# Decays within a chunk: from 16-bit matmuls of differences to broadcast rows read back from memory

## What was changed

The running sums of the own chunk, heads by tokens, are written to memory in 32 bits. For each half of a group one DMA reads its eight rows back into all 128 partitions (512 KB). ScalarE computes relu(cs[j] - cs[i]) head by head in place, with the column of running sums as bias, then one exponential of minus that over 1024 columns. VectorE multiplies the eight heads in one instruction. The 16-bit parts, their masks and the matmuls are gone.

```diff
@@ job list of TensorE
-    for h in dec_at(k):
-        jobs += [("dec", 2 * h), ("dec", 2 * h + 1)]
-LAST_JOBS = [("turn", N_TILES - 2), ("dec", 2 * H2), ("dec", 2 * H2 + 1), ("prefix", PAIRS - 2), ...
+LAST_JOBS = [("turn", N_TILES - 2), ("prefix", PAIRS - 2), ...
@@ build
-    cs_parts = nc.dram_tensor("cs_parts", (PARTS, HEADS, P), BF16).ap()
+    cs_rows = nc.dram_tensor("cs_rows", (HEADS, P), F32).ap()
...
-        decay = sb("decay", [P, 2, 512])
+        decay = sb("decay", [P, 2, HALF_HEADS * P])
@@ SyncE
+            def load_cs(h):
+                if h >= 2:
+                    sp.wait_ge(mix_ready, h - 1)
+                sp.dma_start(decay[:, h % 2, :].rearrange("p (e t) -> p e t", e=HALF_HEADS),
+                             cs_rows[h * HALF_HEADS:(h + 1) * HALF_HEADS, :].partition_broadcast(P)).then_inc(cs_loaded[h % 2], 16)
...
-            sp.wait_ge(part_dve, 4)
-            sp.dma_start(cs_parts.rearrange("k h t -> h k t"), cs_bf[:, :, :]).then_inc(scratch_written, 16)
+            sp.wait_ge(csT_ready, 1)
+            sp.dma_start(cs_rows, csT[:, :]).then_inc(scratch_written, 16)
             sp.wait_ge(scratch_written, 16)
-            sp.wait_ge(copies_ready, 2)
-            for part in range(PARTS):
-                sp.dma_start(... cs_rows ... cs_parts[part] ...)
-            load_flat(0)
+            load_cs(0)
+            load_cs(1)
...
                 for h in half_at(k, 4):
                     load_gate(h + 1)
+                    if h + 2 < HALVES:
+                        load_cs(h + 2)
@@ GpSimd: memsets and selects of cs_rows and cs_flat gone; split_lo(2) follows split_lo(1) directly
@@ ScalarE
             def decays(h):
-                for i in (2 * h, 2 * h + 1):
-                    act.wait_ge(dec_done, i + 1)
-                    if h:
-                        act.wait_ge(mix_ready, i - 1)
-                    nc.scalar.activation(decay[:, i % 2, :], misc_bank[MISC_JOBS.index(("dec", i)) % 2][:, :], ACT.Exp,
-                                         scale=-1.0).then_inc(dec_ready, 1)
+                act.wait_ge(cs_loaded[h % 2], 16 * (h // 2 + 1))
+                act.wait_ge(ecs_ready, 1)
+                for e in range(HALF_HEADS):
+                    head, d = h * HALF_HEADS + e, decay[:, h % 2, e * P:e * P + P]
+                    ins = nc.scalar.activation(d, d, ACT.Relu, bias=cs[:, head:head + 1], scale=-1.0)
+                ins.then_inc(span_ready, 1)
+                act.wait_ge(span_ready, h + 1)
+                nc.scalar.activation(decay[:, h % 2, :], decay[:, h % 2, :], ACT.Exp, scale=-1.0).then_inc(dec_ready, 1)
...
-                nc.scalar.activation(cs_bf[:, 0, :], turn_bank[0][:, 0:P], ACT.Copy).then_inc(part_act, 1)
+                nc.scalar.activation(csT[:, :], turn_bank[0][:, 0:P], ACT.Copy).then_inc(csT_ready, 1)
                 act.wait_ge(cs_done, 1)
+                nc.scalar.activation(cs[:, :], turn_bank[1][:, 0:P], ACT.Copy)
@@ VectorE: copies of cs_rows and cs_flat, and the steps that split the sums in three parts, gone
             def mixes(h):
...
-                for i in (2 * h, 2 * h + 1):
-                    dve.wait_ge(dec_ready, i + 1)
-                    nc.vector.scalar_tensor_tensor(
-                        mix[:, i % 2, :]..., decay[:, i % 2, :]...,
-                        1.0, cb[:, h // 2 % 2, :].unsqueeze(1).to_broadcast([P, 4, P]), ALU.min, ALU.mult).then_inc(mix_ready, 1)
+                dve.wait_ge(dec_ready, h + 1)
+                nc.vector.scalar_tensor_tensor(
+                    flat(mix[:, :, :]).rearrange("p (h t) -> p h t", t=P), decay[:, h % 2, :]...,
+                    1.0, cb[:, h // 2 % 2, :].unsqueeze(1).to_broadcast([P, HALF_HEADS, P]), ALU.min, ALU.mult).then_inc(mix_ready, 1)
@@ TensorE
-            def decay_sums(i):
-
-                h, g = i // 2, i // 4
-                dst = misc("dec", i)
-                pe.wait_ge(rows_loaded, 16 * PARTS)
-                pe.wait_ge(flat_loaded, 16 * (g + 1))
-                n = 2 * (h % 2) + i % 2
-                nc.tensor.matmul(dst[:, :], cs_rows[:, g * P:g * P + P], cs_flat[:, n * 512:n * 512 + 512],
-                                 start=True, stop=True).then_inc(dec_done, 1)
```

More of the change, by code:

```diff
@@ L45 @@
 DT_ROW = C_ROW + GROUPS
[L46 to L49, removed]
 INTER = 1376
@@ L132 @@
 H1, H2 = HALVES - 2, HALVES - 1
-LAST_JOBS = [("turn", N_TILES - 2), ("dec", 2 * H2), ("dec", 2 * H2 + 1), ("prefix", PAIRS - 2), ("turn", N_TILES - 1),
+LAST_JOBS = [("turn", N_TILES - 2), ("prefix", PAIRS - 2), ("turn", N_TILES - 1),
              ("gate", H2), ("yt", H1), ("prefix", PAIRS - 1), ("diag", H2), ("out", H1), ("yt", H2), ("out", H2)]
@@ L212, in build @@
         par = sb("par", [P, GROUPS, PARAMS])
[L213 to L216, removed]
+        cs = sb("cs", [P, HEADS])
+        csT = sb("csT", [P, P])
         ident = sb("ident", [P, P])
@@ L226, in build @@
         dtw_slot = SPLIT_SLOTS - 1
-        a_row = cs_rest
+        a_row = csT
         x1_t = y_off
-        f_silu = decay[:, 0, :]
+        f_silu = decay[:, 0, 0:512]
         f_h = conv[:, 0:2, :].rearrange("p a b -> p (a b)")
@@ L260, in build @@
         scratch_written = sem("scratch_written")
-        rows_loaded = sem("rows_loaded")
-        flat_loaded = sem("flat_loaded")
+        cs_loaded = [sem(f"cs_loaded{i}") for i in range(2)]
         consts_step = sem("consts_step")
         consts_ready = sem("consts_ready")
-        first_ready = sem("first_ready")
-        copies_ready = sem("copies_ready")
         xsq_ready = sem("xsq_ready")
@@ L290, in build @@
         suffix_ready = sem("suffix_ready")
-        part_act = sem("part_act")
-        part_dve = sem("part_dve")
+        csT_ready = sem("csT_ready")
+        span_ready = sem("span_ready")
         whi_ready = sem("whi_ready")
@@ L312, in build @@
         prefix_done = sem("prefix_done")
-        dec_done = sem("dec_done")
         dec_ready = sem("dec_ready")
@@ L447, in _ @@
                 load_tile(n)
-            sp.wait_ge(part_dve, 4)
-            sp.dma_start(cs_parts.rearrange("k h t -> h k t"), cs_bf[:, :, :]).then_inc(scratch_written, 16)
+            sp.wait_ge(csT_ready, 1)
+            sp.dma_start(cs_rows, csT[:, :]).then_inc(scratch_written, 16)
             sp.wait_ge(scratch_written, 16)
-            sp.wait_ge(copies_ready, 2)
-            for part in range(PARTS):
-                sp.dma_start(
-                    cs_rows[part * GROUP_HEADS:(part + 1) * GROUP_HEADS, :].rearrange("h (g t) -> h g t", g=GROUPS),
-                    cs_parts[part].rearrange("(g h) t -> h g t", g=GROUPS)).then_inc(rows_loaded, 16)
-            load_flat(0)
+            load_cs(0)
+            load_cs(1)
             for k in range(N_TILES):
@@ L461, in _ @@
                     load_tile(k + 4)
-                for g in b_at(k, 3):
-                    if g:
-                        load_flat(g)
                 for h in half_at(k, 5):
@@ L498, in _ @@
             nc.gpsimd.memset(below[:, :], 1.0)
-            nc.gpsimd.memset(ones[:, :], 1.0)
-            nc.gpsimd.memset(cs_rows[:, 0:P], 0.0)
-            nc.gpsimd.memset(cs_flat[:, 0:P], 0.0).then_inc(consts_step, 1)
+            nc.gpsimd.memset(ones[:, :], 1.0).then_inc(consts_step, 1)
             pool.wait_ge(consts_step, 1)
@@ L508, in _ @@
                                     base=-1, pattern=[[-1, P]], channel_multiplier=1).then_inc(consts_ready, 1)
[L511 to L519, removed]
             for hf in range(2):
@@ L542, in _ @@
             split_lo(1)
[L544 to L551, removed]
+            split_lo(2)
             for hf in range(2):
@@ L847, in _ @@
                 for h in dec_at(k):
-                    if h == 0:
-                        act.wait_ge(sp_dve, SP_STEPS)
                     decays(h)
@@ L921, in _ @@
             halves = [slice(0, HALF), slice(HALF, TOKENS)]
[L922 to L926, removed]
             for hf, part in enumerate(halves):
@@ L968, in by_token, with tables @@
                         valid_cols[:, 4 * j:4 * j + 4].unsqueeze(2).to_broadcast([P, 4, HEADS]), ALU.mult).then_inc(tok_ready, 1)
-            def first_part():
+            def tables():
                 dve.wait_ge(tok_ready, 4)
[L973 to L983, removed]
                 dve.wait_ge(to_end_ready, 2)
@@ L1003, in cb_low @@
                     dve.wait_ge(prefix_done, 4 * (g - 1))
-                    dve.wait_ge(mix_ready, 4 * (g - 1))
+                    dve.wait_ge(mix_ready, 2 * (g - 1))
                 nc.vector.tensor_tensor(flat(cb_lo[:, g % 2, 0:4, :]), turn_bank[0][:, :],
@@ L1036, in mixes @@
                     dve.wait_ge(diag_done, h)
-                for i in (2 * h, 2 * h + 1):
-                    dve.wait_ge(dec_ready, i + 1)
-                    nc.vector.scalar_tensor_tensor(
-                        mix[:, i % 2, :].rearrange("p (h t) -> p h t", t=P), decay[:, i % 2, :].rearrange("p (h t) -> p h t", t=P),
```

(15 more changed lines are left out.)

## The program it belongs to

```python
Ac   = (-exp(A_log) * softplus(dt)) per head and token of the chunk
A_cs = cumsum(Ac, axis=-1)
L    = exp(segsum(Ac))                 # L[i, j] = exp(A_cs[i] - A_cs[j]) for j <= i, else 0
M    = (C_i . B_j) * L[i, j]           # for each head
Y_diag = M @ (hidden * dt)
```

## The kernel as it stood

| what | value |
|---|---|
| time, median of 3 runs | 787.18 us (787.08 to 787.47) |
| profiled execution, its own time | 786.3 us |
| its span, slowest core (all cores) | 784.3 us (781.2 to 784.3) |
| TensorE matmul busy | 755.7 us, 96% of the span |
| VectorE busy | 532.4 us, 68% |
| ScalarE busy | 467.3 us, 60% |
| GpSimd busy | 455.0 us, 58% |
| mean granted TensorE clock, core 3 | 0.987 |
| DMA, mean | 86 GB/s |
| TensorE's share of the chain that ended last | 86% |

### Its profile

How to read it: one execution, slowest core, us unless ns; L and a number is a source line. 1 busy time by engine, 2 the same in 40 slices (tenths; PEclk the granted TensorE clock), 3 DMA queues, 4 the chain that set the end, 5 groups by cost and what they waited for, 6 DMA issues and landing times.

```text
span 784.3 us, 12142 instructions; the slowest of 8 cores (781.2 to 784.3 us)
## 1 busy us (share of the span) xinstructions
PE 755.7 (96%) x4406; PEld 648.5 (83%) x4406; DVE 532.4 (68%) x785; ACT 467.3 (60%) x694; POOL 455.0 (58%) x331
## 2 busy tenths in 40 slices
PE   5999999999999999999999999999999999995896
PEld 5877888888888888888888888888888888885784
DVE  2698866677766876686747876686757776578533
ACT  4857566574838466565748575656648474845440
POOL 4533856585746675683838666485648574657300
PEclk9899999999999999999999999999999999998899
DMA  7402033223232204023222213212222322014920
GB/s 202 126 19 74 21 87 111 66 81 94 82 95 81 68 28 149 28 81 94 82 94 81 68 44 132 68 41 95 89 88 81 93 71 95 27 34 136 322 101 14
DMA packets 35003, 67.54 MB, mean 86 GB/s; under 512 B 5096, under 2 KB 5480, under 8 KB 34944
## 3 DMA queue, kind: packets, MB, share of 16 engines
q1 hardware_dynamic: 34944, 66.76, 27.1%
HBM read 66.38 MB, written 0.36 MB: 85 GB/s over the span
## 4 chain that ended last, share of the span: by engine, by line
PE 86%; DVE 5%; issue 5%; DMA 1%; ACT 1%; SPq 1%; POOL 0%; POOLq 0%; DVEq 0%; ACTq 0%
PE proj L1204 50%; PE misc L1204 15%; PE turn L1322 7%; PE misc L1349 4%; PE misc L1366 2%; DVE conv L942 2%; PE misc L1368 2%; PE misc L1367 2%; PE turn L1320 2%; DMA mix<-in_w 1%; PE misc L1357 1%; PE misc L1340 1%; PE misc L1293 1%; DVE mix L1039 0%; DVE acc L1090 0%
## 5 line engine op out<-in xcount | busy, mean ns | idle before, releaser
L942 DVE SCALAR_TENSOR_TENSOR conv<-proj,par,conv 128x1023 f32<-128x1023 f32 (+2 forms) x216 | 276.6, 1280 | 127.6 <-ACT conv L710 122.5
L1204 PE MATMUL proj<-h_hi,w_hi 128*128 128x512 f32 x584 | 238.2, 408 | 0.4 <-DVE conv L942 0.4
L1204 PE MATMUL proj<-h_hi,w_lo 128*128 128x512 f32 x584 | 231.0, 396 | 0.0
L1204 PE MATMUL proj<-h_lo,w_hi 128*128 128x512 f32 x584 | 231.0, 395 | 0.0
L537 POOL TENSOR_TENSOR w_lo<-w_raw,w_hi 128x512 fp32r<-128x512 f32 x72 | 94.2, 1308 | 224.2 <-ACT w_hi L661 224.0
L710 ACT ACTIVATE conv<-proj,par 128x1024 f32<-128x1024 f32 x72 | 86.9, 1207 | 137.2 <-PE proj L1204 137.0
L566 POOL TENSOR_TENSOR hs_lo<-hs_f,hs_hi 128x896 fp32r<-128x896 f32 x63 | 134.7, 2138 | 8.4 <-ACT hs_hi L744 7.7
L1204 PEld LDWEIGHTS proj<-h_hi,w_lo 128*128 128x128 f32 x584 | 109.8, 188 | 26.6
L1204 PEld LDWEIGHTS proj<-h_hi,w_hi 128*128 128x128 f32 x584 | 110.0, 188 | 24.1 <-issue 0.8
L1204 PEld LDWEIGHTS proj<-h_lo,w_hi 128*128 128x128 f32 x584 | 110.1, 188 | 21.9
L716 ACT ACTIVATE conv<-conv 128x1024 f32<-128x1024 f32 x72 | 76.3, 1060 | 72.3 <-DVE conv L942 71.6
(11 more groups left out here) (178 smaller groups left out, 1134.0 us busy)
## 6 DMA issues: line engine op xcount, KB each, us to landing
w_raw<-in_w SPq DMA_DIRECT2D x72, 256.0 KB, 4.3
g_raw<-in_w SPq DMA_DIRECT2D x64, 256.0 KB, 3.8
wo_raw<-out_w SPq DMA_DIRECT2D x60, 256.0 KB, 2.8
f_raw<-w_ffn SPq DMA_DIRECT2D x11, 768.0 KB, 12.0
xs<-x SPq DMA_DIRECT2D x4, 512.0 KB, 6.6
w_c<-in_w SPq DMA_DIRECT2D x8, 256.0 KB, 3.7
w_raw<-out_w SPq DMA_DIRECT2D x4, 256.0 KB, 5.5
mix<-in_w SPq DMA_DIRECT2D x1, 256.0 KB, 11.3
```

The costliest lines, as they stand in the source:

```text
L942: nc.vector.scalar_tensor_tensor(dst[:, back:], src[:, 0:TOKENS - back], tap_col(g, ct, TAPS - 1 - back), dst[:, back:], ALU.mult, ALU.add)\
L1204: ins = nc.tensor.matmul(out_ap, lhs[a](i), rhs[b](i), start=j == 0, stop=j == len(products) - 1)
```

## A guess before measuring

TensorE was taken to bound the kernel almost everywhere, so removed matmuls come off one for one. Sum: 787.2 - 6.9 (pairs) - 1.5 (tail) - 0.4 (start) = 778.4 us, range 775.0 to 782.5.

## On the chip

Run time stayed within half a per cent, down by 0.48%.

The changed kernel takes 783.44 us (median of 4 runs, 782.85 to 784.45), the kernel before 787.33 us in the same comparison (787.08 to 787.64): ratio 0.9952, 95% interval 0.994 to 0.9964. That is 3.9 us less, where 8.8 us less was predicted; the time lies just above the range. The profiled executions differ by less, 3.1 us in the span of the slowest core.

The account below looks back on a forecast made before the run.

Parts of the forecast that it names:

- The value of a matmul pair: In the stream of projections on TensorE, each removed pair of matmuls saves 0.46 us; 15 pairs save 6.9 us.
- I expect delays of up to 2 us that TensorE doesn't see: In the halves of groups, ScalarE's added work delays things by up to 2 us, at no cost to TensorE.
- the way to a slower kernel that the prediction called the strongest: ScalarE's 2.2 us more per half delays first taps until projections wait for the convolution: about 789 us; slower given 0.06.
- The room found for the convolution: At ScalarE's busiest place, twelve output matmuls that follow give the convolution 2.8 us more before its PSUM bank is wanted.
- The size of ScalarE's work: Eight short activations more per half on ScalarE, an estimated 2.2 us, 35 us over 16 halves.
- The tail: Without the last matmul pair at 712.14 us ScalarE starts about 5 us sooner on work grown 2.2 us; saves about 1.5 us.
- The start: The kernel's start loses copies, selects and three splitting steps, saving 0.4 us.
- The memory traffic: Broadcast-row reads, 512 KB each, are issued some 60 us ahead, the first two about 15 us; no cost in the sum.

## Looking back

### Why the prediction was wrong

The change took 3.9 us off the kernel (787.33 to 783.44 us), where 8.8 us had been predicted. The main cause: ScalarE's eight new short activations for each half of a group (the clips, 2.44 us) delayed, through GpSimd, a gate projection on TensorE by 0.8 to 0.9 us in the odd half of each group, and so gave back 6.4 of the 7.1 us that the removed matmuls were worth in the seven groups behind the first. "The seven groups" is here the stretch from the start of tile 9's convolution to that of tile 71's, on the median core of the profiled execution.

**The value of a matmul pair was nearly right.** It was put at 0.46 us from the steps in TensorE's timeline. With the clips left out, the seven groups took 587.25 us instead of the 594.34 us of the kernel before: 7.1 us for 14 pairs, 0.51 us each.

**The step that failed: "I expect delays of up to 2 us that TensorE doesn't see".** The prediction checked one consumer of ScalarE's queue, the convolution that must leave its PSUM bank before a projection, at one place, behind an even half, and found room for it. There was room: after the first group TensorE didn't wait for it, so the way to a slower kernel that the prediction called the strongest, projections held up by the convolution, did not come about either. But the queue also holds the high part of the next weights, which releases GpSimd, which splits a hidden tile and then the gate weights that TensorE wants in an odd half. Before the change those were ready 2.1 us ahead; eight clips take 2.44 us, which made them 2.2 us later, and TensorE itself came 0.5 us sooner. The gate projection lost 0.8 to 0.9 us in each odd half, nearly the 1.0 us that the two pairs of the group had given. The seven groups got 0.7 us shorter, not 7.1. This is the main cause, and it was shown twice: with GpSimd's two gate splits put ahead of the hidden split, the clips staying, the seven groups took 587.24 us instead of 593.60; with the clips and exponentials moved into ScalarE's idle times, the work staying, 587.1 us. That kernel took 777.53 us in all, near the 778.4 us predicted for the change as made, but on another chip, where the kernel before took 790.19 us, so that nearness says little.

**The first group was worse than the others.** The room found for the convolution was that of twelve matmuls of the output projection, 2.8 us. In the first group no output is ready, so TensorE doesn't do them, and core 3 shows two waits of TensorE, one for the convolution and one for the gate weights' low part, neither of which the kernel before has there:

```profile
87.14 0.47 PE L1148 MATMUL proj<-h_hi,w_hi 128*128 128x512 f32 x1 [0.50 <-DVE conv L900]
...
92.89 0.38 PE L1148 MATMUL misc<-g_hi,h_hi 128*128 128x256 f32 x1 [0.48 <-POOL g_lo L534]
```

From the start of tile 5's convolution to that of tile 9's this group got 0.8 us longer than in the kernel before; without the clips it got 0.6 us shorter (35.47 us against 36.06).

**The size of ScalarE's work was about right.** Eight short activations were put at 2.2 us and took 2.44 us; its busy time rose by 34.5 us where 35 had been estimated. The Trainium skill, "VectorE: DVE Perf Modes", section "The TRN2 errata", says that ScalarE's instructions with a source in SBUF pay a fixed cost each; the trace agrees: 1024 columns took 2.44 us as eight clips and 1.06 us as one instruction, though that one is the exponential and not a clip.

**The tail was under-sized: 3.0 us instead of 1.5.** The 1.5 us did not follow from the prediction's own terms: ScalarE 5 us sooner on work that grew by 2.2 us would give 2.8. The step foreseen is there: the late matmul at 712.14 us is gone, ScalarE no longer waits for it, and the gate weights' high parts start 7.7 us after the convolution of the last tile began instead of 9.0, 1.3 us sooner. Behind it, VectorE's own instructions became shorter, which nothing in the sum had: on core 3 the last product with the decays took 3.49 us in two instructions before and 2.31 us in one after, and the addition behind it 2.58 us before and 1.77 us after.

```profile
713.38 2.31 DVE L985 SCALAR_TENSOR_TENSOR mix<-decay,cb 128x1024 f32<-128x1024 f32 x1
715.61 1.77 DVE L1036 SCALAR_TENSOR_TENSOR acc<-out_half,cols,acc 128x512 f32<-128x512 f32 x1
```

GpSimd was busy in SBUF all the while in both kernels, and each of these VectorE instructions ended 0.5 to 1.1 us after the GpSimd instruction that had been running when it began, as does the one shape followed below. A sooner start of ScalarE alone brought nothing there: with the clips left out the high parts started another 2.3 us sooner, but VectorE's gate splits took 3.51 us instead of 2.49 and the addition 2.60 instead of 1.77, and the tail took 77.0 to 77.5 us on five cores, as with the clips (77.0 on four). So how the 3.0 us divide between ScalarE's sooner start and VectorE's shorter waits stays open.

**The start** was put at 0.4 us. The stretch between the convolutions of tiles 0 and 5 gave 0.4 us; the one ahead of it was 0.2 us longer in the median, but it differs by 2.6 us and more between the cores of one execution.

**The memory traffic**, 8 MB more, doesn't show in the seven groups: with all the reads in place and the clips left out, they were shorter by 0.51 us a pair, more than the 0.46 us read from the timeline.

### What to carry to other kernels

Where one engine bounds the kernel and another is given more work, its share of busy time says little. List everything that stands behind the new work in its queue, follow each item through the engines it releases up to the bound engine, and compare the smallest time in hand with the new work; take the first group of a loop by itself, since jobs that give room later may not be there yet. If one is short, look first for an idle time of the same engine to move the work to, or for an order of the engine between that serves the bound one first.

### What the runs showed of the hardware

- One shape on VectorE varied twofold with what GpSimd did beside it. It is the product of 1024 columns with both inputs in SBUF, 16 times on core 3 of the changed kernel. Seven times GpSimd was idle, and it took 1.23 us; nine times GpSimd was busy, and it took 1.28 to 2.54 us. Whatever the length, each of the nine ended 1.07 to 1.09 us after the GpSimd instruction that had been running when it began, as here, where that one ended at 346.53 and the product at 347.61:

```profile
344.38 2.15 POOL L528 TENSOR_TENSOR hs_lo<-hs_f,hs_hi 128x896 fp32r<-128x896 f32 x1
```

```profile
345.07 2.54 DVE L985 SCALAR_TENSOR_TENSOR mix<-decay,cb 128x1024 f32<-128x1024 f32 x1
...
380.59 1.23 DVE L985 SCALAR_TENSOR_TENSOR mix<-decay,cb 128x1024 f32<-128x1024 f32 x1 [1.09 <-ACT decay L717]
```

The Trainium skill, "SBUF — State Buffer", section "Who interferes with whom", says that a VectorE instruction with two SBUF inputs contends with a GpSimd instruction that reads SBUF; the nine ends agree with it. No run varied this alone.

- TensorE's granted clock was 1.00 from 40 to 700 us on all eight cores of both kernels. Behind 705 us it was lower in places, and differently on cores that did the same work. On core 6 of the changed kernel TensorE was busy for 2.0 of the 5 us from 730 us; behind that, output matmuls went from a step of 0.24 to 0.43 us:

```profile
735.18 0.43 PE L1300 MATMUL misc<-w_hi,y_hi 128*128 128x512 f32 x1
735.42 0.62 PE L1301 MATMUL misc<-w_lo,y_hi 128*128 128x512 f32 x1
735.83 0.63 PE L1302 MATMUL misc<-w_hi,y_lo 128*128 128x512 f32 x1
736.26 0.63 PE L1300 MATMUL misc<-w_hi,y_hi 128*128 128x512 f32 x1
```

The granted clock from 735 to 740 us was 0.66 in the mean, so part of it passed at the lower level, 1.2 GHz; and core 6 ended 2.6 us behind core 3, 1.6 us of it in the twelve output matmuls from 734.41 us. Core 3 had been busy for 2.15 of the same 5 us, hardly more, and its clock stayed at 1.00 from 735 to 740 us.

- On two neighbouring cores in each of two experiments (0 and 1 with the clips left out, 2 and 3 with the gate splits first) the granted clock stayed at 0.81 from 740 to 770 us, and the last stretch took 83 us instead of 77 to 79; the other six cores had 0.95 to 1.00 there. It moved a total by up to 4 us without touching what was tested, which is why the stretches were compared.
